# A list of tokens by slot, and rows fetched and returned by index, in the experts' stage of a fused attention and expert kernel

## The diff under test

The rows xn are stored once in token order (2 MB), and expert_rows is no longer cleared nor scattered into. A list of tokens by slot is made on chip instead: VectorE compares each slot's tile number (held) and place in the tile (here) with counters, GpSimd multiplies the first by the token's number plus one, and PE sums the products with 32 matmuls in two of the turns over shared tiles. The list gives, for each routed tile, the 128 rows to take and the 128 rows of expert_results to write; padding slots take row 0 and write to rows of their own. GpSimd fetches the rows of each routed tile by an indirect DMA, 8 tiles ahead, into the ring xn, and stores each result tile by an indirect DMA into two tables in token order. At the end SyncE reads both tables with eight plain transfers of 512 KB, and writes the output in four transfers in place of 16. The turns are all unrolled in place of a loop over the later ones.

```diff
             for a in range(2):
                 copy_k(0, a)
 
-            sp.wait_ge(s_zeros, 1)
-            sp.dma_start(rows.rearrange("(t p) d -> p t d", p=P),
-                         y[:, 0:1, :].broadcast_to([P, rows.shape[0] // P, D])).then_inc(s_rows_zero, 16)
             for g in range(NT // TC):
                 sp.wait_ge(s_vcopied, (g + 1) * TC)
                 sp.dma_start(v_all[:, :, g * TC * DK:(g + 1) * TC * DK].rearrange("h p c -> p h c"),
...
-                        if m == 0 and half == 0:
-                            act.wait_ge(s_rows_zero, 16)
...
-        ys = nc.dram_tensor("expert_results", [TILES * P, D], F32, kind="Internal").ap()
+        RING = NT
+        CHUNK = 8
+        CHUNKS = TOPK * NT // CHUNK
+        LIST_TURNS = (3, 5)
+        LEAD = 8
+        ys = nc.dram_tensor("expert_results", [TOPK * N + TILES * P, D], F32, kind="Internal").ap()
+        GROUP = 4
 
...
+        rem = sb("rem", [P, TOPK, NT], U32)
+        remf = sb("remf", [P, TOPK, NT])
+        base = sb("base", [P, TOPK, NT])
+        iota_s = sb("iota_s", [P, P])
+        number = sb("number", [P, TOPK, NT])
+        here = sb("here", [P, 2, CHUNK, P], F32R)
+        held = sb("held", [P, TOPK, NT, TILES], F32R)
+        second = sb("second", [P, TILES])
+        known = sb("known", [P, TILES])
+        spare = sb("spare", [P, TILES])
+        trash = sb("trash", [P, TILES])
+        take = sb("take", [P, TILES], U32)
+        give = sb("give", [P, TILES], U32)
...
-        gate_xT = xin[:, :, :].rearrange("p (b h) (j n) -> p b (h j) n", b=2, n=P)
+
+
+        back = [xn[:, :, :], w1[:, :, :, :].rearrange("p e j h -> p (e j h)")[:, 0:NT * D].rearrange("p (t d) -> p t d", d=D)]
+        gate_xT = yo[:, :, :].rearrange("p (b h) (j n) -> p b (h j) n", b=2, n=P)
+        big = yo[:, :, :].rearrange("p k d -> p (k d)")[:, 0:E * TILES]
 
...
-            for quad in range(LOOP // UNROLL):
-                body(quad)
-            with eng.Fori(LOOP // UNROLL, ALL // UNROLL) as quad:
+            for quad in range(ALL // UNROLL):
                 body(quad)
             body(ALL // UNROLL, DEPTH)
...
-            def load(quad, k):
-
-                i = (quad - NT // UNROLL) * UNROLL + k
-                sp.dma_start(xin[:, k, :], xs[bass.ds(i * P, P), :]).then_inc(s_xin[k], 16)
-
-
-
-            sp.wait_ge(s_scat, 16 * TOPK * NT)
-            sp.wait_ge(s_eid, 1)
-            sp.wait_ge(s_w, 16 * (2 + 2 * E))
-            for k in range(UNROLL):
-                load(NT // UNROLL, k)
-            with sp.Fori(NT // UNROLL + 1, ALL // UNROLL) as quad:
-                for k in range(UNROLL):
-                    sp.wait_ge(s_xt, quad * UNROLL + (k - UNROLL + 1))
-                    load(quad, k)
-            for t in range(NT):
-                sp.wait_ge(s_res, t + 1)
-                sp.dma_start(out[t * P:(t + 1) * P, :], xacc[:, t, :]).then_inc(s_out, 16)
-            sp.wait_ge(s_out, 16 * NT)
+            sp.wait_ge(s_xn, NT)
+            for t in range(0, NT, 4):
+                sp.dma_start(xs[t * P:(t + 4) * P, :].rearrange("(t p) d -> p t d", p=P), xn[:, t:t + 4, :]).then_inc(s_rows, 16)
+            for b in range(UNROLL):
+                sp.wait_ge(s_given[b], 16 * (TILES // UNROLL))
+            for g in range(NT // GROUP):
+                for k in range(TOPK):
+                    sp.dma_start(back[k][:, g * GROUP:(g + 1) * GROUP, :],
+                                 ys[k * N + g * GROUP * P:k * N + (g + 1) * GROUP * P, :].rearrange("(t p) d -> p t d", p=P)).then_inc(s_back[g], 16)
+            for g in range(NT // GROUP):
+                sp.wait_ge(s_res, (g + 1) * GROUP)
+                sp.dma_start(out[g * GROUP * P:(g + 1) * GROUP * P, :].rearrange("(t p) d -> p t d", p=P),
+                             xacc[:, g * GROUP:(g + 1) * GROUP, :]).then_inc(s_out, 16)
+            sp.wait_ge(s_out, 16 * NT // GROUP)
 
...
-            pool.iota(iota_j[:, :], [[P, JT]], base=0, channel_multiplier=0, allow_small_or_imprecise_dtypes=True).then_inc(s_const, 1)
+            pool.iota(iota_j[:, :], [[P, TILES]], base=0, channel_multiplier=0, allow_small_or_imprecise_dtypes=True).then_inc(s_const, 1)
+            pool.iota(iota_s[:, :], [[1, P]], base=0, channel_multiplier=0, allow_small_or_imprecise_dtypes=True).then_inc(s_const, 1)
+            pool.iota(number[:, :, :], [[N, TOPK], [P, NT]], base=1, channel_multiplier=1, allow_small_or_imprecise_dtypes=True).then_inc(s_const, 1)
+            pool.iota(trash[:, :], [[P, TILES]], base=TOPK * N + 1, channel_multiplier=1, allow_small_or_imprecise_dtypes=True).then_inc(s_const, 1)
 
...
-            pool.wait_ge(s_place, 1)
+            pool.wait_ge(s_const, 9)
             for k in range(TOPK):
-                for t in range(NT):
-                    pool.indirect_dma_start(xs, bass.IndirectOffsetOnAxis(slot[:, k, t:t + 1], 0),
-                                            xn[:, t, :], None).then_inc(s_scat, 16)
-            with pool.Fori(NT // UNROLL, ALL // UNROLL) as quad:
-                for k in range(UNROLL):
-                    pool.wait_ge(s_yo, quad * UNROLL + (k + 1))
-                    i = (quad - NT // UNROLL) * UNROLL + k
-                    pool.dma_start(ys[bass.ds(i * P, P), :], yo[:, k, :]).then_inc(s_ys[k], 16)
-            for b in range(UNROLL):
-                pool.wait_ge(s_ys[b], 16 * (TILES // UNROLL))
-            for t in range(NT):
-                b = t % GATHER
-                if t >= GATHER:
-                    pool.wait_ge(s_res, t - GATHER + 1)
-                for k in range(TOPK):
-                    pool.indirect_dma_start(yg[:, b, k, :], None, ys,
-                                            bass.IndirectOffsetOnAxis(slot[:, k, t:t + 1], 0)).then_inc(s_yg[b], 16)
+                pool.wait_ge(s_held, k + 1)
+                pool.tensor_tensor(held[:, k, :, :], f32(held[:, k, :, :]),
+                                   number[:, k, :].rearrange("p (t a) -> p t a", a=1).broadcast_to([P, NT, TILES]), ALU.mult).then_inc(s_named, 1)
+
+            def fetch(r):
+
+                pool.wait_ge(s_xt, r + 1)
+                pool.indirect_dma_start(xn[:, r % RING, :], None, xs,
+                                        bass.IndirectOffsetOnAxis(take[:, r:r + 1], 0)).then_inc(s_xin[r % RING], 16)
+
+            pool.wait_ge(s_rows, 16 * NT // 4)
+            pool.wait_ge(s_listed, 3)
+            for r in range(LEAD):
+                fetch(r)
+            for r in range(TILES):
+                if r + LEAD < TILES:
+                    fetch(r + LEAD)
+                pool.wait_ge(s_yo, NT + r + 1)
+                pool.indirect_dma_start(ys, bass.IndirectOffsetOnAxis(give[:, r:r + 1], 0), yo[:, r % UNROLL, :],
+                                        None).then_inc(s_given[r % UNROLL], 16)
...
+            def token_list(part):
+
+                for c in (2 * part, 2 * part + 1):
+                    pe.wait_ge(s_here, c + 1)
+                    pe.wait_ge(s_named, c * CHUNK // NT + 1)
+                    for m in range(CHUNK):
+                        g = c * CHUNK + m
+                        last = pe.matmul(ps_count[:, 0:TILES], here[:, c % 2, m, :], held[:, g // NT, g % NT, :],
+                                         start=(g == 0), stop=(g == TOPK * NT - 1))
+                    last.then_inc(s_list, 1)
+
             def weights(i, value):
...
-                    if is_shared(i):
-                        src = xn[:, i, :]
-                        if i > 0:
-                            pe.wait_ge(s_xc, i)
-                    else:
-                        src = xin[:, k, :]
-                        pe.wait_ge(s_xin[k], (quad - NT // UNROLL + 1) * 16)
+                    src = xn[:, i % RING, :]
+                    if not is_shared(i):
+                        pe.wait_ge(s_xin[i % RING], (i // RING) * 16)
+                    if i > 0:
                         pe.wait_ge(s_xc, i)
                     for j in range(J):
                         last = pe.transpose(ps_x[:, j * P:(j + 1) * P], src[:, j * P:(j + 1) * P], ident[:, :])
...
+                if quad * UNROLL + k in LIST_TURNS:
+                    token_list(LIST_TURNS.index(quad * UNROLL + k))
...
-                dve.tensor_copy(slot[:, :, :], slotf[:, :, :]).then_inc(s_place, 1)
+                link(dve.tensor_copy(slot[:, :, :], slotf[:, :, :]))
+                linked()
+                link(dve.tensor_scalar(rem[:, :, :], slot[:, :, :], P - 1, None, ALU.bitwise_and))
+                linked()
+                link(dve.tensor_copy(remf[:, :, :], rem[:, :, :]))
+                linked()
+                link(dve.tensor_tensor(base[:, :, :], slotf[:, :, :], remf[:, :, :], ALU.subtract))
+                dve.wait_ge(s_const, 9)
+                linked()
+                for k in range(TOPK):
+                    dve.tensor_tensor(held[:, k, :, :], base[:, k, :].rearrange("p (t a) -> p t a", a=1).broadcast_to([P, NT, TILES]),
```

(93 more changed lines are left out.)

## What the kernel has to compute

```python
def reference(x, adj, ...):
    x = x + gnn(layernorm(x), adj, ...)      # 8 heads of masked attention, 2048 x 2048
    x = x + ffn(layernorm(x), ...)

def ffn(x):                                  # N = 2048, D = 256, I = 192, E = 16, K = 2
    h = xf @ shared_w1 + shared_b1
    z = swiglu5(h, shared_act) @ shared_w2 + shared_b2
    gate_probs = softmax(xf @ gate_w + gate_b)
    w, idx = top_k(gate_probs, K)
    w = w / sum(w)
    cw = sum(one_hot(idx, E) * w[..., None], axis=1)
    he = einsum('nd,edh->enh', xf, expert_w1) + expert_b1[:, None, :]
    te = swiglu5(he, expert_act)             # clip, sigmoid, product
    oe = einsum('enh,ehd->end', te, expert_w2) + expert_b2[:, None, :]
    return einsum('ne,end->nd', cw, oe) + z
```

## Where the time went without the edit

| what | value |
|---|---|
| time, median of 3 runs | 1189.46 us (1188.78 to 1190.01) |
| span of the profiled execution | 1190.1 us |
| its PE / DVE / ACT / POOL busy | 87% / 79% / 65% / 21% |
| DMA queue q1 (SyncE's and others' plain transfers) | 51.33 MB, 15.2% of 16 engines |
| DMA queue q0 (GpSimd's transfers) | 18.88 MB, 7.3% of 16 engines |
| last routed result ready | 1136.4 us into the span |

### Its profile

How to read it: one execution, slowest core, us unless ns; L and a number is a source line. 1 busy time by engine, 2 the same in 40 slices (tenths; PEclk the granted TensorE clock), 3 DMA queues, 4 the chain that set the end, 5 groups by cost and what they waited for, 6 DMA issues and landing times. The chain is left out here.

```text
span 1190.1 us, 20177 instructions
## 1 busy us (share of the span) xinstructions
PE 1034.9 (87%) x5668; PEld 841.1 (71%) x5669; DVE 938.5 (79%) x1916; ACT 770.8 (65%) x1450; POOL 247.5 (21%) x291
## 2 busy tenths in 40 slices
PE   3779999999999999999999999999996885999910
PEld 2668877778787877778777877877885653777710
DVE  7579978888797888888798888878886484888833
ACT  1458878787787878778787877878874332444400
POOL 3120112002111200211020021102002364112155
PEclk9899999999999999999999999999998687999965
DMA  9990010010001001000100010010002982233234
GB/s 152 150 333 12 1 42 22 1 36 22 6 0 36 27 1 33 22 8 0 36 27 1 20 29 14 0 36 9 1 1 58 259 291 90 88 101 101 84 112 122
DMA packets 51022, 70.84 MB, mean 60 GB/s; under 512 B 11856, under 2 KB 41232, under 8 KB 50704
## 3 DMA queue, kind: packets, MB, share of 16 engines
q1 hardware_dynamic: 43472, 51.33, 15.2%
q0 software_dynamic: 7488, 18.88, 7.3%
HBM read 51.32 MB, written 23.07 MB: 63 GB/s over the span
## 5 line engine op out<-in xcount | busy, mean ns | idle before, releaser
L635 DVE TENSOR_TENSOR pl<-pt,ph 128x512 fp32r<-128x512 f32 x512 | 333.3, 684 | 61.0 <-ACT ph L536 59.6
L624 DVE CUSTOM_DVE_ANT_0 pr<-slot,mask 128x1024 f32<-128x1024 f32 x256 | 309.4, 1217 | 42.3 <-issue 27.2
L536 ACT ACTIVATE ph<-pt 128x512 fp32r<-128x512 f32 x512 | 292.9, 598 | 70.6 <-PE pt L481 55.8
L481 PE MATMUL pt<-ident,pr 128*128 128x128 f32 x2048 | 300.3, 274 | 27.4 <-DVE pl L635 19.7
L531 ACT ACTIVATE pr<-pr,nbias 128x1024 f32<-128x1024 f32 x256 | 294.1, 1149 | 37.5 <-DVE nbias L629 37.3
L481 PEld LDWEIGHTS pt<-ident,pr 128*128 128x128 f32 x2048 | 249.3, 141 | 89.7 <-DVE pl L635 23.8
L415 PE MATMUL po<-ph,v 128*128 128x512 f32 x512 | 236.7, 462 | 2.3 <-PE slot L397 2.0
L465 PE MATMUL slot<-kh,q 128*128 128x512 f32 x512 | 204.9, 400 | 20.0 <-DVE mx L624 13.5
L368 POOL TENSOR_TENSOR xacc<-xacc,y 128x512 f32<-128x512 f32 x64 | 82.8, 1294 | 620.8 <-ACT y L549 620.8
L466 PE MATMUL slot<-kl,q 128*128 128x512 f32 x512 | 201.7, 394 | 0.0
L416 PE MATMUL po<-pl,v 128*128 128x512 f32 x512 | 201.4, 393 | 0.0
(11 more groups left out here) (156 smaller groups left out, 1178.2 us busy)
## 6 DMA issues: line engine op xcount, KB each, us to landing
expert_rows<-y SPq DMA_DIRECT2D x1, 6144.0 KB, 36.9
w<-in_L_ffn_expert_w_dram SPq DMA_DIRECT2D x16, 384.0 KB, 10.3
xin<-expert_rows SPq DMA_DIRECT2D x48, 128.0 KB, 2.1
expert_results<-yo POOLq DMA_DIRECT2D x48, 128.0 KB, 2.0
mask<-in_adj_dram POOLq DMA_DIRECT2D x4, 1024.0 KB, 28.3
kh<-kh SPq DMA_DIRECT2D x16, 256.0 KB, 3.4
kl<-kl SPq DMA_DIRECT2D x16, 256.0 KB, 3.1
v_all<-pr SPq DMA_DIRECT2D x4, 1024.0 KB, 10.4
```

The source lines that it names most:

```text
L481: last = pe.transpose(pts[kt % WAYS][:, t * P:(t + 1) * P], pr[:, m % 2 * TC + t, kt * P:(kt + 1) * P], ident[:, :])
L536: act.activation(ph[:, kt % RING, :], pts[kt % WAYS][:, :], ACT.Copy).then_inc(s_ph, 1)
L624: dve.tensor_tensor_reduce(pr[:, i, cols], slots[k % 2][:, :], mask[:, qt, cols], 1.0, -3.0e38, ALU.add, ALU.max, mx[:, i, half:half + 1]) ...
L635: dve.tensor_tensor(pl[:, kt % RING, :], pts[kt % WAYS][:, :], f32(ph[:, kt % RING, :]), ALU.subtract).then_inc(s_pl, 1)
```

## On the chip

The kernel now needs 2.6% less time.

| kernel | median us | range us | runs |
|---|---|---|---|
| before | 1189.74 | 1188.78 to 1191.53 | 4 |
| after | 1158.32 | 1157.84 to 1158.72 | 4 |

The ratio is 0.9737, with a 95% interval of 0.9723 to 0.975: 31.4 us less. The spans of the two traces, 1190.1 and 1156.2 us, differ by 33.9 us. Where both are known, a span is about 2 us shorter than its execution's device time (1156.2 beside 1158.24 us), so the trace of before shows one of that kernel's longer executions.

What follows compares the result with a forecast made beforehand. GpSimd's indirect transfers were taken to set the 53.7 us end and PE's 12.1 us wait before the routed tiles. Savings of 25.5 + 2 - 3 + 3 = 27.5 us gave 1162 us, range 1150 to 1173.

Steps and rivals of the forecast that it cites:

- The end: After the last result: eight plain 512 KB transfers replace 32 gathers, 28 us in place of 53.7, 25.5 us saved.
- The middle: Before the routed tiles: PE's 12.1 us wait goes, making the list costs 10 us, so 2 us are saved.
- The routed turns: Turns over routed tiles: stay near 2.6 us, GpSimd's two indirect transfers a tile (2.56 us) sometimes fall behind, 3 us lost.
- The start: Before the expert block: without the 6 MB clear v_all's stores land sooner, ending VectorE's 2.5 us wait; 3 us saved.
- the two small terms: The routed turns, forecast to lose 3 us, and the start, forecast to save 3 us.
- strongest counter-case: Routed tiles: beside busy VectorE two indirect transfers cost 3.2 us a tile, 48 tiles lose 29 us, 1191 us; slower: 0.04.

## Looking back

### Why the prediction was right, and where it was wrong

**The main cause.** The kernel is 31.4 us faster (1189.74 to 1158.32 us) mostly because its end no longer hangs on GpSimd. With the old end put back alone (results stored by slot, 32 indirect gathers, 16 output transfers) it took 1180.87 us, so 22.6 of the 31.4 us come from the end; with the new end alone in the old scheme it took 1169.97 us, 20.1 us faster than before, though that kernel also carried the making of the list. By the traces the rest is 3.0 us in the routed turns, 2.2 us in the middle, and 3.4 us by which GpSimd's closing drain outlasted SyncE's for longer in the old kernel than with its end put back. No run puts the gathers back without the 16 output transfers; in the old end it was the gathers that VectorE's sums waited for. Before, GpSimd issued one 128-row gather every 1.25 us, and 32 of them set the pace; after, eight plain transfers of 512 KB do the same reading, and VectorE's sums set it, 14.75 us for 16 tiles. The Trainium skill, "DMA: Bandwidth & Descriptors" (SWDGE vs HWDGE vs iDMA), says that GpSimd computes the descriptors of its transfers in software, while those from SyncE are generated by hardware; the trace fits that, with 0.95 us of GpSimd's time for each gather of 128 rows, and a plain read of 512 KB issued every 0.55 us at first.

**The end, forecast at 28 us in place of 53.7: right.** The two traces give 28.1 and 54.2 us, from the start of a result that is ready 0.4 us later. The forecast's own two figures differ by 25.7 us, of which it used 25.5. The parts were 4.4 us for the last indirect store (4 forecast), 5.5 us to the first sum (4), 14.75 us of sums (16; a tile takes 0.92 us and not twice 0.49, as neighbouring sums start 0.4 to 0.5 us apart), and 3.4 us to the end (4). So part of the exactness is luck: two parts were too short by 1.9 us, two too long by 1.9 us. One part was right for an incomplete reason. The last 4.5 us of the old end weren't gathers or sums: SyncE was through at 1185.4 us, and the program waited for GpSimd's closing drain until 1189.9 us. The forecast had these in its 53.7 us without knowing of them, and they went because GpSimd's last indirect transfer now lies 25 us before the end. With one more indirect transfer near the end the changed kernel took 9.6 us more, of which that drain was 8.0 us.

**The middle, forecast at 12.1 us of wait gone for 10 us of list: right.** The gap between the last shared and the first routed transpose shrank by 12.3 us, and the last shared transpose came 10.1 us later after the gate's logits. The wait went for the reason given, as GpSimd fetched the first tiles from 977.18 us on, 17 us before the last shared transpose. The 10 us were a guess that no row gave, so that it came so close is luck in part. The list's largest part is a stop of PE for VectorE's comparisons, in the waits between 945 and 960 us:

```profile
PE ps_count L969 <- DVE here L1193: 12.8, 1, 12.8
```

PE had stopped there for 6.9 us before as well, for the work on the slots, so 5.9 us of this stop are new.

**The routed turns, forecast 3 us slower: wrong, 3.0 us faster.** The step that failed was that two indirect transfers a tile, 2.56 us against a turn of 2.60 us, would make the turns wait for GpSimd now and then. They didn't: with one of the two transfers replaced by a plain one, the routed stretch took the same 131.13 us. A stretch of GpSimd's timeline in the changed kernel (start us, us, idle time before it):

```profile
1040.56 0.99 POOL L926 DMA_INDIRECT expert_results<-yo,give  x1 [0.30 <-issue]
1041.86 0.97 POOL L915 DMA_INDIRECT xn<-expert_rows,take  x1 [0.31 <-PE ps_x L986]
1043.13 0.99 POOL L926 DMA_INDIRECT expert_results<-yo,give  x1 [0.30 <-issue]
```

From 1015.9 to 1113.3 us GpSimd never paused for more than 0.31 us, and a pair took 2.60 us in the mean, as long as a turn, so there was no room left at all. Yet it didn't fall behind: each store began 0.3 to 0.9 us after its result was ready (0.3 us where the store was plain), and each fetch was issued 5.9 us or more before PE transposed its rows, of which landing took some 2 us after the issue. And the prediction charged a wait of PE at its length only. With a wait of 13.54 us put back before the routed tiles, the kernel took 15.4 us more. PE was busy from the first instruction behind the wait on, but for its first 3 us it ran at a granted clock of 0.50, so that the first turn took 4.31 us and not 2.60. In the old kernel the clock stayed at 0.50 for longer, and the first turn took 5.18 us: from the first to the third routed transpose it took 7.85 us, and 5.20 us after the change. These 2.7 us of the 3.0 are the clock, which the old kernel lost in its wait. Unrolling the loop gave the other 0.3 us (unrolled alone, the old kernel took 1189.43 us beside 1189.78 us, which is within the noise). The Trainium skill, "TensorE: Matmul & The Clock Gate" (Part 1: The HAM clock gate), names 1.2 GHz as the clock of a PE that was idle and 2.4 GHz of a busy one; the trace agrees, with 0.50 after the old kernel's wait and 1.00 without one.

**The start, forecast at 3 us saved: not borne out.** The wait of 2.5 us on the stores of v_all did vanish, but with the 6 MB clear put back the kernel took only 0.6 us more (1158.94 beside 1158.32 us), though the wait was there again with 3.3 us. The expert block began 1.2 us later in the mean of four traces with the clear than in four without it, and this start varies by some 2 us within each group. So the term is about 1 us, no clearer than the noise. The step that was mis-sized is the charge of the wait at its full length and more; most of it didn't reach the end of the kernel.

**The sum.** 1162 us was forecast and 1158.32 measured, inside the range. The end and the middle were within 1 us; the two small terms missed by 6 us (the routed turns, which were forecast to lose 3 and gained 3) and by 2 us (the start), in opposite directions, so the sum is closer than its terms. The forecast's strongest counter-case, that GpSimd's issuing slows beside a busy VectorE, didn't come. Its rows over the routed turns after the change (mean ns after the busy time):

```profile
L926 POOL DMA_INDIRECT expert_results<-yo,give x45 | 45.3, 1006 | 42.2 <-DVE yo L1266 30.6 <-issue 11.6
L915 POOL DMA_INDIRECT xn<-expert_rows,take x39 | 38.7, 992 | 11.9 <-PE ps_x L986 7.9 <-issue 4.0
```

That is 1.00 us beside a VectorE that is 86% busy, and 0.95 us in the old end, where VectorE was mostly idle. The Trainium skill, "SBUF — State Buffer" (SBUF: two separate sides), warns that VectorE's 2-port operations can lock GpSimd out of writing descriptors; in these turns an issue takes no more than 0.05 us longer, and no run shows whether that is the lock.

### What to carry to other kernels

Where one engine issues many small indirect transfers in a row and nothing else runs, let the indexed writes happen tile by tile under the compute, into tables in the final order, and read them back in a few large plain transfers. Count a wait of the matmul engine ahead of a pipeline as its length plus what the lower clock costs behind it, 1.7 to 2.7 us here. An engine that is busy or issuing for the whole of a turn of 2.60 us may still be free of charge: here its fetches had landed some 4 us before their rows were needed, which may be why; no run fetched later.

### What the runs showed of the hardware

GpSimd's closing drain is not free. It ended 9.3 us after the last indirect transfer's issue in the kernel before, 7.9 us after it in the changed kernel and 5.9 us after it in the changed kernel with the old end; where it began with nothing under way, it took 8.0 us. So an indirect transfer close to the end lengthens the program: its span grew by 9.0 us where one was issued, and waited for, 3.3 us before what had been the end. Why the drain takes that long, and why it ends 5.9 us after the issue in one kernel and 9.3 in another, stays open. The Trainium skill, "VectorE: DVE Perf Modes" (The DRAIN you can't avoid), puts the drains of a program's opening and closing at a constant of about 12 ns on all engines; for SyncE the closing drain is near it (7 ns), for ScalarE (0.41 us), VectorE (0.52 us) and GpSimd it isn't, and the measurement decides.

VectorE's comparison over 1024 columns with two inputs in SBUF takes 1.21 us alone, while two that run beside GpSimd's multiplications take 4.91 us together, 2.45 us each. VectorE's timeline after the change, then GpSimd's:

```profile
955.35 4.91 DVE L1193 TENSOR_TENSOR here<-remf,iota_s 128x1024 fp32r<-128x1024 f32 x2
...
961.88 1.21 DVE L1193 TENSOR_TENSOR here<-remf,iota_s 128x1024 fp32r<-128x1024 f32 x1
```
```profile
954.71 4.47 POOL L909 TENSOR_TENSOR held<-held,number 128x768 fp32r<-128x768 f32 x2 [24.08 <-DVE held L1186]
```

The traces of the five other kernels with the list repeat it (4.91 and 1.21 us). The Trainium skill, "SBUF — State Buffer" (SBUF: two separate sides), says that a VectorE operation with two SBUF inputs and a GpSimd operation that reads SBUF share a port pair under an exclusive lock, the other being blocked; the traces fit that, though no run here moved the multiplications away to show it alone. An estimate: 4.91 less twice 1.21 is some 2.5 us of the list's 10.
